# Indirect transfers in a two-layer graph network: gathers without a bounds check, and one register for the scatter's check

## What was changed

The gathers of `x`, of `dst_rows` and of `vt` pass no bound. The scatter keeps its check, but its bound comes from a register that is loaded once from an on-chip cell, where before the bound was a constant given with each transfer.

```diff
+        last_node = sb("last_node", [1, 1], I32)
...
+                pool.iota(last_node[:, :], pattern=[[0, 1]], base=N - 1, channel_multiplier=0).then_inc(chunks_known, 1)
...
+                pool.wait_ge(chunks_known, 8)
...
-                dve.wait_ge(chunks_known, 7)
+                dve.wait_ge(chunks_known, 8)
...
+            last_row = pool.value_load(last_node[0:1, 0:1], min_val=0, max_val=N - 1)
             for j in range(BLOCKS):
...
                     pool.indirect_dma_start(
                         agg, bass.IndirectOffsetOnAxis(ap=row_i[:, a:a + 1].bitcast(U32), axis=0),
-                        rec[:, a, 0:ROW], None, bounds_check=N - 1, oob_is_err=False).then_inc(stored[j % 2], 16)
+                        rec[:, a, 0:ROW], None, bounds_check=last_row, oob_is_err=False).then_inc(stored[j % 2], 16)
...
                                 pool.indirect_dma_start(
                                     xg[s][:, a:a + D], None, x,
                                     bass.IndirectOffsetOnAxis(ap=idx_stage[s][:, i:i + 1].bitcast(U32), axis=0),
-                                    bounds_check=N - 1, oob_is_err=False).then_inc(gathered[s], 16)
+                                    bounds_check=None).then_inc(gathered[s], 16)
...
                         bass.IndirectOffsetOnAxis(ap=step_i[:, c:c + 1].bitcast(U32), axis=0),
-                        bounds_check=ET - 1, oob_is_err=False).then_inc(step_rows_in, 16)
+                        bounds_check=None).then_inc(step_rows_in, 16)
...
                             bass.IndirectOffsetOnAxis(ap=src_e[:, i:i + 1].bitcast(U32), axis=0),
-                            bounds_check=N - 1, oob_is_err=False).then_inc(msg_in[g % MSG_RING], 16)
+                            bounds_check=None).then_inc(msg_in[g % MSG_RING], 16)
```

## The computation

```python
h = relu(layernorm(x))
# layer 1 (GAT, 4 heads)
xl, xr, e = h @ W_l + b_l, h @ W_r + b_r, edge_attr @ W_e
g = leaky_relu(xl[src] + xr[dst] + e, 0.2)
alpha = segment_softmax(einsum(g, att), dst)
out = segment_sum(xl[src] * alpha, dst) + bias
x = x + gelu(batchnorm(out) * gamma + beta + h)
# layer 2 (GCN, with self loops)
h = relu(layernorm(x)) @ W
x = x + segment_sum(h[row] * dis[row] * dis[col], col) + b      # dis = 1/sqrt(degree)
```

## The kernel as it stood

| what | value |
|---|---|
| median of the runs | 2421.22 us |
| the profiled execution, its span | 2419.66 us, 2417.9 us |
| GpSimd busy | 1659.1 us (69%) |
| TensorE matmul, weight load busy | 1392.9 us, 1087.9 us |
| VectorE busy, ScalarE busy | 1535.8 us, 1081.3 us |
| GpSimd busy, first 1000 us | 763.8 us; idle between its transfers otherwise |
| VectorE busy, 1300 to 1700 us (dense stage) | 91.6, 93.3, 92.9 and 91.9 us of each 100 |
| TensorE busy, 2000 to 2300 us (last stage) | 93.8, 94.8 and 95.6 us of each 100, granted clock 0.50 |
| first and last gather of x (L581) start | 14.0 us, 1064.0 us |
| first and last scatter (L425) start | 1148.9 us, 1711.3 us |

### One profiled run, no edit

One profiled execution on the slowest core, in us unless ns is written; L12 is line 12 of the kernel. 1 busy time (PEld: TensorE's weight loads), 2 busy tenths in 40 slices (PEclk: granted clock), 3 DMA queues, 4 the chain that ended last, 5 costly groups with the idle time before them and its releaser, 6 DMA issues. The chain is left out here.

```text
span 2417.9 us, 34395 instructions
## 1 busy us (share of the span) xinstructions
PE 1392.9 (58%) x7038; PEld 1087.9 (45%) x7039; DVE 1535.8 (64%) x4553; ACT 1081.3 (45%) x2805; POOL 1659.1 (69%) x1592
## 2 busy tenths in 40 slices
PE   1341616262433425253047877878744689999998
PEld 0221405141322314142024444444434589999998
DVE  5448575666757585856459999999942345555555
ACT  1433526252534435351047877777610123444444
POOL 6777777777777777740877777777447777777600
PEclk9665858676766767686568888888855555555555
DMA  6422414132323222110046777666552357878875
GB/s 87 103 72 53 118 43 117 34 99 72 98 72 95 74 71 73 44 37 15 17 148 213 210 218 220 210 214 206 173 128 47 82 128 154 177 177 184 188 165 112
DMA packets 445813, 287.07 MB, mean 119 GB/s; under 512 B 363297, under 2 KB 394383, under 8 KB 445681
## 3 DMA queue, kind: packets, MB, share of 16 engines
q1 hardware_dynamic: 388455, 237.18, 35.9%
q0 software_dynamic: 50496, 48.42, 9.9%
q10 hardware_dynamic: 6730, 0.21, 0.7%
HBM read 172.85 MB, written 116.72 MB: 120 GB/s over the span
## 5 line engine op out<-in xcount | busy, mean ns | idle before, releaser
L581 POOL DMA_INDIRECT work<-in_x,idx_stage x784 | 812.2, 1036 | 250.2 <-issue 238.8
L1340 PE MATMUL ps<-rec,work 128*128 x2368 | 522.8, 422 | 104.7 <-POOLq L1263 76.7
L425 POOL DMA_INDIRECT agg<-rec,row_i x392 | 441.6, 1127 | 205.7 <-issue 118.0
L1340 PEld LDWEIGHTS ps<-rec,work 128*128 128x128 f32 x2368 | 510.5, 332 | 117.7 <-issue 117.2
L1267 POOL DMA_INDIRECT rec<-vt,edge_tab x392 | 391.5, 999 | 120.8 <-issue 112.3
L731 PE MATMUL ps<-ident,work 128*128 128x128 f32 x392 | 85.1, 383 | 469.8 <-ACT work L622 469.8
L1370 DVE TENSOR_TENSOR work<-ps,norm_x 128x1024 f32<-128x1024 f32 x152 | 186.1, 1224 | 252.1 <-PE ps L1340 246.6
L622 ACT ACTIVATE work<-work,small 128x64 f32<-128x64 f32 x784 | 265.8, 426 | 125.8 <-DVE small L844 125.8
L1290 ACT ACTIVATE ps<-ps,rec 128x64 f32<-128x64 f32 x784 | 168.9, 303 | 293.5 <-PE ps L1340 292.2
L731 PEld LDWEIGHTS ps<-ident,work 128*128 128x128 f32 x392 | 65.4, 197 | 481.6 <-ACT work L622 481.6
L689 ACT ACTIVATE work<-work,nw 128x64 f32<-128x64 f32 x588 | 199.9, 429 | 89.5 <-DMA work<-in_x 57.5
(11 more groups left out here) (217 smaller groups left out, 2233.6 us busy)
## 6 DMA issues: line engine op xcount, KB each, us to landing
work<-in_x SPq DMA_DIRECT2D x98, 512.0 KB, 4.2
agg<-work SPq DMA_DIRECT2D x49, 520.0 KB
work<-agg SPq DMA_DIRECT2D x49, 520.0 KB, 4.2
x1t<-work SPq DMA_DIRECT2D x49, 512.0 KB, 5.1
vt<-work SPq DMA_DIRECT2D x49, 512.0 KB, 6.7
work<-vt SPq DMA_DIRECT2D x98, 256.0 KB
work<-x1t SPq DMA_DIRECT2D x98, 256.0 KB
out_x<-work SPq DMA_DIRECT2D x97, 256.0 KB, 3.0
```

Source lines behind the costliest of these rows:

```text
L425: pool.indirect_dma_start(agg, bass.IndirectOffsetOnAxis(ap=row_i[:, a:a + 1].bitcast(U32), axis=0), rec[:, a, 0:ROW], None, bounds_check= ...
L581: pool.indirect_dma_start(xg[s][:, a:a + D], None, x, bass.IndirectOffsetOnAxis(ap=idx_stage[s][:, i:i + 1].bitcast(U32), axis=0), bounds_ ...
L1340: last = pe.matmul(acc[:, bass.ds(to[k], D)], onehot[:, r * OH + k * P:r * OH + (k + 1) * P], msgs[:, bass.ds(of[k], D)], start=False, sto ...
```

## Forecast, written ahead of the run

GpSimd's indirect transfers, some 1040 on the path, were taken to set the pace. The hidden register move gave 0, a 10 ns check would give 2411 us; with duration and gap staying, it forecast 2419 us, range 2365 to 2426.

## Timing with the edit

Faster: a run takes 2.2% less time than it did.

The kernel takes 2366.89 us (median of 4 runs, 2365.52 to 2370.39) against 2421.09 us before, a ratio of 0.9778 (95% interval 0.9761 to 0.9795). It is 54.2 us faster.

What follows compares the result with a forecast made beforehand.

Steps and rivals of the forecast that it cites:

- some 1040 transfers on the path: First stage, first block's scatters, part of last stage: each nanosecond off one transfer is worth about 1 us.
- about 210 of `vt`: Last stage: gathers on the path until TensorE takes the chain at 2059.24 us, at 1.0 us plus some 0.3 us gap.
- the register move is hidden: GpSimd's sequencer: moves come every 0.51 us against 1.3 us per transfer, so removing 29 ns each gives nothing.
- the gap stays: GpSimd between gathers: the idle 0.30 us behind each transfer was taken to remain.
- I take it that both the 997 ns and the gap stay.: GpSimd's gathers: neither the 997 ns duration nor the 0.30 us gap changes without a bound.
- the largest saving that the prediction worked out: GpSimd's transfers: if the whole 29 ns sat in the gap, 30 us less, to 2391 us.
- The failed term: GpSimd's work per transfer without a bound: left open, 10 ns would give 2411 us; the 997 ns taken to stay.
- no row ties the 997 ns to the check or frees them of it: Scatters keep the check, skip some rows and have the same gap, so no row ties duration or gap to it.
- the case without one: Whole kernel: no gain from the missing check; time within 0.2% had chance 0.47, faster by over 0.2% 0.42.

## Looking back

### Why the prediction was right about the path and wrong about the size

- **The main cause.** GpSimd takes 997 ns for a gather of 128 rows with a bound and 947 ns without one, and some 1000 gathers one behind the other decide the time (784 of `x` in the first stage, some 200 of `vt` in the last). With the gathers of both tables and of `dst_rows` unchecked and the scatter untouched the kernel took 2365.69 us (0.9775 of before), as good as the whole change's 2366.89 us (0.9778).
- **Right: which transfers count.** The prediction counted some 1040 transfers on the path (784 gathers of `x`, about 210 of `vt` and the first block's 49 scatters), so that one nanosecond off each is worth about 1 us. 50 ns on the gathers brought 54.2 us; 13 ns more on them, in the mode that treats a row beyond the bound as an error, cost 14.5 us. The 49 scatters did not become shorter, since they keep their check.
- **Right: the register move is hidden.** The change also takes away a register move of 29 ns on GpSimd's sequencer for each transfer; the prediction gave it no worth, since the sequencer runs ahead of the engine. With every check kept and the bound in a register loaded once, the moves of the gathers and scatters were gone and the kernel took 2421.46 us, 1.0005 of before, within 0.15% either way.
- **Right: the gap stays.** GpSimd's idle time between two gathers of `x` is 0.305 us before and after.
- **Wrong: "I take it that both the 997 ns and the gap stay."** This made the likeliest case 2419 us, when 2366.89 was measured. That lies 2 us above the low edge of the range of 2365 to 2426, and this edge was luck: the largest saving that the prediction worked out ended at 2391 us, and no sum stands behind 2365. The failed term is GpSimd's own work per transfer, set at 0 ns and measured at 50 ns. The largest size that the prediction tried was 29 ns, the length of the move, for a saving of 30 us; that number has nothing to do with what the check costs. What the text had noted, that no row ties the 997 ns to the check or frees them of it, called for an expected gain between the cases, and not for the case without one. By its own rule of 1040 transfers 50 ns are 52 us, and 2421 less 52 is 2369; over some 990 gathers alone they are about 50 us, and what the measured 54.2 us has above that lies in gathers that ran far over the median, as the first stage below shows.
- **A row that could not decide.** The scatter with its check and its skipped rows takes a median of 985 ns, close to the gather's 997 ns, and was the only other kind of transfer that the prediction weighed. Both are checked, so the closeness says nothing of a transfer without a check.
- **The first stage passed it on one to one.** 784 times 50 ns are 39.2 us; the last gather of `x` started 45.2 us earlier. The other 6 us come from transfers that ran far over the median: the mean lies 39 ns above it before and 31 ns after, and 784 times 8 ns are 6.3 us. Whether they too became shorter by the missing check is not settled. GpSimd was busy with the gathers of `x` for 812.2, 810.3 and 809.6 us in the three kernels that check them and skip quietly (before, every check kept, only those of `vt` unchecked), and for 767.0, 770.1 and 767.0 us in the three that do not check them. The averages differ by 42.7 us, 3.5 more than the medians give, and kernels of one kind by up to 3.1 us. From the first scatter to the first gather of `vt` the length hardly changes (625.1 and 625.4 us); in the dense stage VectorE is the busiest engine (92% before and after).
- **The last stage passed on less than half.** With the gathers of `vt` alone unchecked the kernel took 2410.82 us, 9.9 us less, though 392 times 50 ns are 19.6 us. GpSimd paces the stage until enough messages have arrived. After that (2100 to 2300 us, before) TensorE is busy 95 to 96% of the time at a granted clock of 0.50, the level of 1.2 GHz, and its 523 us of matmuls do not shrink. What the faster gathers bring is that TensorE gets its work earlier: in the first 250 us of the stage TensorE was busy 159.3 us before and 168.4 us after, 9.1 us more, beside the 8.2 us by which the stage became shorter; with the gathers of `vt` alone unchecked it was 168.6 us, with those of `x` alone 160.0. At 50 ns a gather 8.2 to 9.9 us are the saving of 164 to 198 gathers, so the prediction's about 210 in this stage were close. It read them from the point at which the chain of waits goes over to TensorE, 285 us into the stage before. That point is a weak guide: after the change it lies 393 us in, which by the same reading would be some 310 gathers, although TensorE was busy over 47 of 50 us from 200 us into the stage, where before it was so from 250 us.

Windows of TensorE's granted clock and busy time show the parts of the last stage. Columns: window us, then length and the busy time of PE, PEld, DVE, ACT and POOL with their counts, the granted clock, DMA share, GB/s. First the kernel before:

```profile
1823.00:1873.00 50.00, 23.45 (x105) 22.72 (x106) 13.35 (x14) 4.48 (x18) 38.24 (x39) 0.50 0.22 46
...
1774.00:2024.00 250.00, 159.34 (x705) 151.65 (x706) 92.30 (x107) 46.35 (x177) 191.01 (x191) 0.51 0.49 99
...
1974.00:2024.00 50.00, 44.45 (x201) 43.36 (x202) 23.08 (x25) 16.73 (x66) 38.33 (x39) 0.50 0.65 140
...
2100.00:2200.00 100.00, 94.84 (x433) 92.89 (x432) 51.65 (x55) 46.68 (x181) 76.55 (x77) 0.50 0.82 182
```

Then the kernel after, the first three lines as far into the stage:

```profile
1777.00:1827.00 50.00, 27.32 (x123) 26.47 (x123) 13.43 (x15) 4.48 (x18) 37.80 (x41) 0.50 0.28 58
...
1728.00:1978.00 250.00, 168.40 (x749) 161.10 (x750) 97.50 (x113) 51.00 (x195) 188.82 (x199) 0.51 0.52 106
...
1928.00:1978.00 50.00, 47.14 (x216) 46.04 (x215) 25.60 (x27) 18.18 (x72) 37.85 (x40) 0.50 0.71 155
...
2100.00:2200.00 100.00, 95.39 (x435) 93.38 (x435) 51.92 (x55) 47.68 (x189) 75.46 (x81) 0.50 0.84 187
```

In the first window 41 gathers fall in place of 39, whole or in part, and TensorE gets 18 matmuls more to do. In the window from 200 to 250 us into the stage TensorE is busy 47.14 of 50 us after the change and 44.45 before it. In the last window it is busy 95% in both kernels, and there a faster gather changes nothing.

What stays open is how the 50 ns arise inside GpSimd's work on the 128 rows (comparing the indices, fetching the bound, or another course of its program), and whether a scatter would gain as much: ours needs its check to leave rows out, and one without it was not tried. The Trainium skill, "DMA: Bandwidth & Descriptors", section "SWDGE vs HWDGE vs iDMA", says that descriptors for transfers issued from GpSimd are computed by software on its cores. The traces are consistent with that, since the duration of the transfer follows what is asked of it (947, 997 and 1010 ns); none shows the cores' work itself.

### What to carry to other kernels

Where GpSimd's indirect transfers follow each other without a wait, count those on the path and look at what each asks of GpSimd: leaving the bound off a gather whose indices are known to be valid saved 50 ns of 1.3 us here, and the error mode of the check costs 13 ns more than the quiet one. Removing a register move from the sequencer is worth nothing while it runs ahead of its engine. And when no row bears on a cost that a change removes, take a middle value for it and not zero.

### What was not expected of the hardware

- The length of an indirect transfer depends on its options: medians of 944 to 947 ns without a bound, 997 to 1000 ns with one and quiet skipping, 1010 ns with one and the error mode, all for 128 rows of 64 floats. The gap of 0.30 us behind it was the same with each.
- Some gathers take over 3 us where one VectorE instruction runs, the `tensor_tensor` of L1024 (L1028 after), and not beside others of the same length. In the timeline of the kernel before (start us, us, engine, line):

```profile
602.66 3.42 DVE L1024 TENSOR_TENSOR rec<-rec,work 128x3136 f32 x1
...
603.73 3.21 POOL L581 DMA_INDIRECT work<-in_x,idx_stage  x1 [0.30 <-issue]
...
607.90 3.42 DVE L1030 TENSOR_TENSOR rec<-rec,ps 128x3136 f32 x1
...
608.55 1.00 POOL L581 DMA_INDIRECT work<-in_x,idx_stage  x1 [0.30 <-issue]
```

and in that of the kernel after:

```profile
198.99 3.41 DVE L1028 TENSOR_TENSOR rec<-rec,work 128x3136 f32 x1
200.09 3.13 POOL L585 DMA_INDIRECT work<-in_x,idx_stage  x1 [0.30 <-issue]
```

Both long gathers end some 0.8 us after the VectorE instruction does (606.94 against 606.08, 203.22 against 202.40 us). It is so each time: either trace has seven gathers of `x` over 2 us, all beside this instruction, and so has each of the other five. L1024 reads both its inputs from SBUF, the large on-chip memory (`rec`, `work`). L991, L1017 and L1030 are of the same size and length but read one input from PSUM, the memory of TensorE's results (`ps`), and no gather beside them took over 1.17 us. A gather that was under way before L1024 began kept its length. The gathers end 0.86 to 0.89 us after VectorE where they are checked and 0.80 to 0.83 us where they are not, which suggests that most of a transfer's work, and the 50 ns too, come after the wait. No run changed that instruction, so the cause is read from this match and not shown by an experiment. Together the seven run over the median by 17 us before and 16 after.

The Trainium skill, "SBUF — State Buffer", section "A bandwidth-pool intuition that's wrong (but worth ruling out)", describes such a wait: a transfer issued from GpSimd beside a VectorE `tensor_copy` cannot have its descriptors written until VectorE releases a shared port, and is blocked until about 115 ns after VectorE's end. These rows fit a lock of that kind, here beside a `tensor_tensor`. The 115 ns cannot be read from them, since they show only the end of the whole transfer, 0.80 to 0.89 us after.
